# Cross attention: the transpose of the normalised residual as two-byte halves

### Which function is being tuned?

```python
def _L0_xattn_ref(query, key, value, mask, Wq, bq, Wk, bk, Wv, bv, Wo, bo):
    q = _split_heads(query @ Wq + bq)
    k = _split_heads(key @ Wk + bk)
    v = _split_heads(value @ Wv + bv)
    scores = jnp.einsum('bhqd,bhkd->bhqk', q, k) / jnp.sqrt(jnp.float32(DK))
    scores = jnp.where(mask[:, None, :, :] == 0, jnp.float32(-1000000000.0), scores)
    p_attn = jax.nn.softmax(scores, axis=-1)
    x = jnp.einsum('bhqk,bhkd->bhqd', p_attn, v)
    x = x.transpose(0, 2, 1, 3).reshape(query.shape[0], -1, D)
    return x @ Wo + bo
...
x = _layernorm(x + _L0_attn_ref(x, L0_attn_Wp, L0_attn_bp, L0_attn_Wv, L0_attn_Wo), axis=-1)
x = _layernorm(x + _L0_xattn_ref(x, ctx_1024, ctx_1024, mask_BxSxS2_ik1, ...), axis=-1)
x = _layernorm(x + _L0_ffn_ref(x, L0_ffn_w_gate, L0_ffn_w_up, L0_ffn_w_down), axis=-1)
```

### Which lines change?

A new helper reads each fp32 element of `res` as two two-byte halves. For each block of 128 x 128 it makes two bf16 transposes, one of all low halves and one of all high halves, which land side by side in the same PSUM bank. ScalarE's copy reads them as unsigned 16-bit integers, 1024 for each partition, and writes them interleaved, so that they stand as fp32 again in `resT`. A bf16 identity is made once at the start.

```diff
--- before.py
+++ after.py
@@ -10,6 +10,7 @@
 F16 = mybir.dt.float16
 BF16 = mybir.dt.bfloat16
 I32 = mybir.dt.int32
+U16 = mybir.dt.uint16
 
 P = 128
 D = 512
@@ -74,6 +75,15 @@
     pass
 
 
+def turn_halves(nc, core, place, rows, n):
+
+    halves = rows.bitcast(BF16).rearrange("p (k s) -> p k s", s=2)
+    for part in range(2):
+        last = nc.tensor.transpose(place.bitcast(BF16)[:, part * n:(part + 1) * n], halves[:, :, part],
+                                   core.identity_half[:])
+    return last
+
+
 def bc(ap, shape):
     return ap.broadcast_to(shape)
 
@@ -92,6 +102,7 @@
 
         core.identity = sb("identity", [P, P])
         core.identity16 = sb("identity16", [P, P], F16)
+        core.identity_half = sb("identity_half", [P, P], BF16)
         core.ones = sb("ones", [P, P])
         core.causal = sb("causal", [P, P], F16)
         core.minus_half = sb("minus_half", [P, NT])
@@ -183,7 +194,8 @@
         def _(dve):
             dve.wait_ge(made, 9)
             nc.vector.tensor_copy(core.identity16[:], core.identity[:]).then_inc(made, 1)
-            dve.wait_ge(made, 10)
+            nc.vector.tensor_copy(core.identity_half[:], core.identity[:]).then_inc(made, 1)
+            dve.wait_ge(made, 11)
 
 
 def after(eng, sem, count):
@@ -1118,8 +1130,7 @@
                         rows_times(cT[n], t, bank(k), wo2)
                 elif kind == "turn":
                     for d in range(ND):
-                        last = nc.tensor.transpose(bank(k)[:, d * P:(d + 1) * P], xs[n][:, t, d * P:(d + 1) * P],
-                                                   core.identity[:])
+                        last = turn_halves(nc, core, bank(k)[:, d * P:(d + 1) * P], xs[n][:, t, d * P:(d + 1) * P], P)
                 elif kind == "query":
                     for d in range(ND):
                         last = nc.tensor.matmul(bank(k), wq[:, d, t * P:(t + 1) * P], xT[:, d, :],
@@ -1176,8 +1187,9 @@
                 u, t = job[1:]
                 made.wait(act, k, job)
                 if kind == "turn":
-                    ins = nc.scalar.activation(xT[:, :, t * P:(t + 1) * P],
-                                               bank(k).rearrange("p (d q) -> p d q", q=P), ACT.Copy)
+                    ins = nc.scalar.activation(
+                        xT[:, :, t * P:(t + 1) * P].bitcast(U16).rearrange("p d (q s) -> p d s q", s=2),
+                        bank(k).bitcast(U16).rearrange("p (d s q) -> p d s q", q=P, s=2), ACT.Copy)
                 elif kind == "query":
                     ins = nc.scalar.activation(qT[:, t, :], bank(k), ACT.Identity, bias=bq_col[:, t:t + 1])
                 elif kind == "softT":
```

### What did one profiled run look like?

One profiled execution on the slowest core, in us unless ns is written; L12 is line 12 of the kernel. 1 busy time (PEld: TensorE's weight loads), 2 busy tenths in 40 slices (PEclk: granted clock), 3 DMA queues, 4 the chain that ended last, 5 costly groups with the idle time before them and its releaser, 6 DMA issues. The chain is left out here.

```text
span 1631.1 us, 37594 instructions
## 1 busy us (share of the span) xinstructions
PE 1528.2 (94%) x15664; PEld 806.6 (49%) x15664; DVE 1331.6 (82%) x1488; ACT 952.0 (58%) x1106; POOL 261.9 (16%) x277
## 2 busy tenths in 40 slices
PE   7996999999999999996999999989999699999997
PEld 6774544544444454543555555555555244444443
DVE  3665799999999999994688787687775699999995
ACT  1111899999999999991444554445533344444442
POOL 0000000000000000001122122222222034444444
PEclk9998999999999999997999999999998899999998
DMA  7999742516244451603535335345200344444443
GB/s 238 242 261 210 199 104 64 122 40 146 68 101 108 112 121 49 138 15 113 157 101 172 116 111 172 76 137 172 66 1 1 117 104 116 117 116 116 116 108 73
DMA packets 253096, 192.19 MB, mean 118 GB/s; under 512 B 134416, under 2 KB 211088, under 8 KB 252944
## 3 DMA queue, kind: packets, MB, share of 16 engines
q1 hardware_dynamic: 238160, 182.65, 43.3%
q10 hardware_dynamic: 14784, 7.34, 1.6%
HBM read 118.11 MB, written 42.47 MB: 98 GB/s over the span
## 5 line engine op out<-in xcount | busy, mean ns | idle before, releaser
L727 ACT ACTIVATE probs<-psum 128x1024 f32<-128x1024 f32 (+1 forms) x576 | 524.5, 1000 | 56.0 <-PE psum L661 28.4
L769 DVE TENSOR_TENSOR sums<-sums,probs 128x2048 f32<-128x2048 f32 (+2 forms) x224 | 414.6, 1851 | 20.8 <-ACT probs L727 1.4
L657 PE MATMUL psum<-queryT,keyT 128*32 128x512 f16 (+3 forms) x5120 | 335.5, 349 | 14.9 <-ACTq L42 14.4
L673 PE MATMUL psum<-probs,value 128*32 128x512 f32 (+3 forms) x2560 | 296.6, 530 | 15.5 <-ACT numer L732 13.4
L657 PEld LDWEIGHTS psum<-queryT,keyT 128*32 128x32 f16 x5120 | 156.0, 97 | 212.8 <-issue 127.3
L1462 PE MATMUL psum<-ternaryT,xqT 128*128 128x512 bf16 x1024 | 228.2, 381 | 15.4 <-DMA xqT<-xq 12.6
L1493 ACT ACTIVATE hid<-psum,undo 128x512 f32<-128x512 f32 x128 | 87.5, 685 | 157.0 <-PE psum L1462 156.9
L1462 PEld LDWEIGHTS psum<-ternaryT,xqT 128*128 128x128 bf16 x1024 | 100.5, 98 | 138.7 <-DMA xqT<-xq 13.4
L1204 POOL TENSOR_TENSOR rstd<-moments,eps 128x4 f32<-128x4 f32 x16 | 3.2, 201 | 867.4 <-DVE moments L1278 867.4
L310 PE MATMUL psum<-w_vz,xT 128*128 128x296 f32 x512 | 129.2, 416 | 8.6 <-PEq L158 8.6
L1125 PE MATMUL psum<-resT,xw_q 128*128 128x512 f32 x256 | 118.7, 619 | 13.0 <-ACT qT L1182 12.3
(11 more groups left out here) (104 smaller groups left out, 1843.1 us busy)
## 6 DMA issues: line engine op xcount, KB each, us to landing
keyT<-feat_d SPq DMA_DIRECT2D x128, 128.0 KB, 3.1
queryT<-feat_d SPq DMA_DIRECT2D x64, 256.0 KB, 4.7
feat_d<-featT SPq DMA_DIRECT2D x8, 1024.0 KB, 5.5
value<-v_d SPq DMA_DIRECT2D x32, 256.0 KB, 5.9
ctxT_d<-numer SPq DMA_DIRECT2D x32, 256.0 KB
tree_ctxT<-ctxT_d SPq DMA_DIRECT2D x8, 1024.0 KB, 5.7
tree_inverse<-inverse_d SPq DMA_DIRECT2D x32, 256.0 KB, 8.3
x_in<-in_x SPq DMA_DIRECT2D x8, 1024.0 KB, 12.2
```

What stands on the lines that cost most here:

```text
L657: last = nc.tensor.matmul(to[k:k + 32, bank, at:at + CH - q0], keyT[:, kt // NT, h, keys:keys + 32], queryT[:, qc, h, q0:CH], start=True, ...
L673: last = nc.tensor.matmul(psum[32 * h:32 * h + 32, NUM, q0:CH], value[:, kt // NT, kt % NT, 32 * h:32 * h + 32], probs[n % RING][:, h, q0:CH],
L727: nc.scalar.activation(into, heads, ACT.Exp, scale=1.0 / DEPTH).then_inc(exped.sem, 1)
L769: nc.vector.tensor_tensor(into[:, :, q0:CH], other[:, :, q0:CH], tile[:, :, q0:CH], ALU.add)\
```

### How fast was the old version?

| what | value |
|---|---|
| median of 3 runs | 1626.06 us (1620.51 to 1631.04) |
| the profiled execution | 1632.89 us |
| its span in the profile | 1631.1 us |
| TensorE matmuls, busy | 1528.2 us (94%) |
| VectorE, busy | 1331.6 us (82%) |
| ScalarE, busy | 952.0 us (58%) |
| GpSimd, busy | 261.9 us (16%) |
| mean granted clock of TensorE | 0.974 of full speed |

### Did it help?

The kernel now needs 0.75% more time.

| | before | changed |
|---|---|---|
| median of 20 runs each | 1626.46 us | 1638.19 us |
| lowest and highest | 1617.36, 1633.01 us | 1627.65, 1647.91 us |
| ratio changed to before | | 1.0075 (95% interval 1.0056 to 1.0094) |
| the profiled execution, its span | 1632.89 us, 1631.1 us | 1642.76 us, 1640.9 us |
| mean granted clock in it | 0.974 | 0.969 |

What follows compares the result with a forecast made beforehand. TensorE was taken to set the pace and gain next to nothing, while ScalarE's longer copies delay it: first unit about 1.1 us, last up to 1.9, sum +3 us, plus about 1 us of leftovers: 1630 us, range 1620 to 1643.

Steps and rivals of the forecast that it cites:

- TensorE gains nothing: Query transposes: two half-cost two-byte passes replace each fp32 one, 32 of about 60 ns, again some 2.0 us a unit.
- The strongest rival: TensorE's stride-four-byte loads take 100 ns a pass or worse: 1.2 us more per unit, 1642 us; slower by over 1%: 0.18.
- Wrong in size: the copy: ScalarE's query copy, 512 to 1024 elements per partition: 0.60 to 1.05 us, 0.45 us more, times 32 = 14.4 us.
- the inner units absorb it: Six inner units lose nothing: the 2.05 us wait ahead of the fourth query product takes up the copies' delay.
- a delay of 1.9 us: Each unit's query products start about 1.9 us later, as the last of four copies ends near 881.4 instead of 879.2.
- a wait that the prediction named: With three banks in turn, the fourth tile's transposes wait briefly for the first copy; no separate cost given.
- the old 0.7 us: First unit: only 0.7 us of wait right on the copy, so it pays about 1.1 us.
- The last: Last unit: pays up to 1.9 us for the later query products.

### Why was the prediction right on the range, and short on the size?

The prediction said 1630 us, 1620 to 1643, most likely within 1%: a small loss. The kernel takes 1638.19 us against 1626.46, ratio 1.0075 (1.0056 to 1.0094). Sign and range held; the loss was 12 us where 4 were forecast. In part the range held by luck: it reached up to 1643 us to leave room for weight loads that might be slow on TensorE, and these cost nothing, while what did carry the kernel to 1638 us was not in the forecast.

**The main cause.** ScalarE's copy of each transposed tile grew from 0.60 to 1.32 us, and TensorE waits for it. With this copy alone put on the old fp32 transposes the kernel took 1639.83 us, ratio 1.0117 (1.0071 to 1.0164). With the two-byte transposes kept and only half of the data copied, in 0.60 us, it took 1625.69 us, ratio 1.0011 (0.9991 to 1.0032). So the copy is the whole loss, as far as the intervals tell. The two-byte copy takes so long because it handles twice the elements and writes them two apart, and about half of the loss reaches the kernel as delay, the other half through TensorE's clock.

**Right: TensorE gains nothing.** The prediction took from the trace before that a bf16 pass of a given width takes half of an fp32 one, so that two of them cost as much as one: 2.0 us a unit. It is 2.01 us for 32 transposes, against 2.06 us for 16. They follow each other every 56 ns (24 in 1.51 us, the last one's 0.22 us taken off). The Trainium skill, "TensorE: Matmul & The Clock Gate", section "Wait — 56ns, not 53.3ns?", gives 55.6 ns for a matmul of 128 columns at full clock, and this trace agrees. The strongest rival, that two-byte weights read at a stride of four bytes load slowly, fell: their loads do take 98 ns each in the median, but the passes still go every 56 ns, so the loads hold nothing up.

**Wrong in size: the copy.** 1.05 us was taken for it, from another pass of 1024 elements out of PSUM, so 0.45 us more a copy. That holds for 1024 halves in plain order: with such a copy on the old transposes it took 1.03 us and the kernel 1627.81 us, ratio 1.0024 (1.0004 to 1.0044), about the loss that was forecast, though by other terms (the inner units, which were to pay nothing, paid 0.4 us each). The change writes the halves two elements apart, and that copy takes 1.32 us. A stride on the reading side too made no difference (1.32 us again), so it is the write that costs. The Trainium skill, "ScalarE: Activation LUTs", section "What ACT_TABLE_LOAD costs", gives 186 ns + 0.833 ns an element for an activation with immediate scale and bias; worked out from it, the estimates are 613 ns for 512 and 1039 ns for 1024 elements. The trace agrees for both contiguous copies (598 and 1028 ns) and not for the one with the stride, where the measured 1324 ns decides.

**Wrong: "the inner units absorb it".** The kernel before waited 2.05 us ahead of each inner unit's fourth query product, at the end of a chain through VectorE's scores and ScalarE's exp. The prediction took the copies not to touch this chain, and let a delay of 1.9 us vanish in the wait. The new wait of 1.74 us for the last copy did vanish there, and 0.27 us of the old one was left at full clock. But the copies do touch the chain. The first copy keeps the fourth tile's transposes waiting 0.61 us for a PSUM bank, a wait that the prediction named and gave no cost of its own. GpSimd's addition to `res` needs that tile and starts 2.8 us instead of 2.15 us behind the unit's first transpose; VectorE's subtraction, 1.44 us long by itself, ended 1.3 us behind the addition in every inner unit compared; the exp waits for it. So the chain itself came about 0.67 us later, and at full clock a unit takes 62.27 instead of 61.59 us. The sizes go together in four kernels: with the copy of half the data there is no wait for the bank, and a unit takes 61.53 us; with the copy of 1.03 us that wait is 0.33 us, the addition starts 0.42 us later than before, and a unit takes 62.02 us. No run kept the long copy and took the wait for the bank away, so this link is read from the timelines.

Over six inner units that is at most 4 us, as one of them had no wait for the bank. The first unit, where TensorE waited for the copy 2.38 us instead of 0.69, adds 1.7 us. The prediction set the old 0.7 us off against the delay, but a wait that is itself on the copy can't absorb a longer copy. The last, in which no such wait follows, adds about 1.8 us (5.5 us from its first transpose to its first query pass, 3.7 before).

**Missing: the clock.** The prediction counted a microsecond of waiting as a microsecond, and took a wait moved ahead of the query products to be worth the same as one ahead of the last of them. But behind the new waits the granted clock often went from 1.00 to 0.50, and 24 query passes took 12.2 to 13.6 us in place of 10.57. All 256 of them came to 127.2 us against 118.7, 8.5 us more for the same work; falls elsewhere in the stage that were there before and not after take back some of it. With idle TensorE time filled by useless products of the wait's own length, from the third unit on, the 24 passes were back at 10.5 to 10.6 us in all those units and the kernel took 1634.01 us, ratio 1.0039 (1.0021 to 1.0057): more work, and less time. About half of the loss is therefore the clock, the other half the delay. That split is rough: the intervals of the changed kernel and of the filled one touch at 1.0056, and the delays above add up to as much as 7.5 us. The same filling in all eight units raised the mean clock from 0.9735 to 0.978 as well, but took 1636.48 us, ratio 1.0073 (1.0052 to 1.0094), since one unit got an unexplained gap of 2.27 us, in which TensorE waited for nothing that the profile shows, and lost 4.5 us to it and what followed. The spread from run to run goes with the clock: the changed kernel's fastest run of 20 (1627.65 us) had a mean clock of 0.979, its slowest (1647.91 us) one of 0.966, and 0.013 of 1640 us is 21 us.

### What carries over to other kernels?

Before data is split into halves to make TensorE's passes cheaper, count passes times their cost on both sides: here two half-cost passes replaced one, and the joining copy on ScalarE, more elements and a strided write, was pure loss on an engine that TensorE waits for. A copy between two TensorE steps can be on the critical path even when its engine is 58% busy. When an existing wait is to absorb a new delay, follow the chain that ends this wait on every engine: here a wait of 0.61 us for a bank reached it by way of GpSimd and VectorE. And look at which matmuls stand behind the new wait: where the clock falls to half, it is those that pay.

### What did the runs show of the hardware?

- ScalarE's copy of 128 x 1024 two-byte elements from PSUM took 1.03 us to consecutive elements and 1.32 us to every second one.
- A wait of 1.7 us, with one of 0.6 us that ended 1.7 us before it began, was enough for the granted clock to go from 1.00 to 0.50 behind it in five of six units; single waits of 2.05 us did it in three of six in the kernel before. The remaining one of the six (the kernel's second unit) had the same waits and kept its clock, so the same code gives either. Waits of 0.33 and 0.97 us had a fall behind them in two of five units.
- An fp32 product of 512 columns is two passes of 0.43 us, and an fp32 transpose of 128 columns one of 0.12 us.
- VectorE's subtraction of 128 x 1232 elements took 1.44 us in the median, and 4.7 to 5.7 us where GpSimd's addition of 128 x 2048 ran beside it; it then ended 1.3 us behind the addition, in the kernel before and with each form of the copy.
- With a few more TensorE instructions in every unit, a gap of 2.27 us without a visible wait stood in one of them; with them from the third unit on there was none. What makes it wasn't tried.
